# Cross-attention and gated feed-forward kernel: the last microseconds in another order, the last group's products in float32 side by side, and the early tiles' gates on the vector engine

## The edit

The fourth group's transposed hidden state is kept in float32, and its query and uncertainty products are one float32 pass each; the query products and slot products of two tiles go to different columns or rows of the array. The low parts of the hidden state and the 5 keep-warm products go away. The gate array of the early tiles is made by VectorE, five operations before its Tanh and three behind it (weight and bias of the gate are taken into the Tanh). GpSimd makes only two bases of gates and 5 additions of gated tiles, plus the residual of one tile. VectorE finishes 7 early tiles and the last group's 4, ScalarE and GpSimd 5 early ones. The Ln table is loaded by a dummy call ahead of the tail and the Tanh table by another behind the logarithm. Uncertainty, gelu and learned part of the fourth group are done for four tiles at once in place of two times two. The up projections get other banks, and all engines' orders and that of the stores are new.

```diff
+        late_query = spare[3][:, 0:PAIR]
+        late_hT = spare[2 * NG - 1]
...
-        SHARED = [t for pair in PAIRS[0:4] for t in pair]
-        FINISHED = [*PAIRS[4], *range(TILES - TPG, TILES), *PAIRS[5]]
+        L = TILES - TPG
+        BY_VECTOR = [*PAIRS[0], PAIRS[1][1], PAIRS[3][0], PAIRS[4][0], PAIRS[3][1], PAIRS[4][1], L + 1, L, L + 2, L + 3]
+        BY_SCALAR = [PAIRS[1][0], *PAIRS[2], *PAIRS[5]]
+        V, S = BY_VECTOR, BY_SCALAR
+        STORES = [(V, 0), (V, 1), (V, 2), (S, 0), (V, 3), (S, 1), (S, 2), (V, 4), (V, 5), (V, 6), (S, 3), (S, 4),
+                  (V, 7), (V, 9)]
...
+        pv_both = stack.enter_context(nc.psum_tensor("pv_ps", [P, 2, GROUP], F32))
+        out_both = stack.enter_context(nc.psum_tensor("out_ps", [P, 2, HID], F32))
+        pv_ps, out_ps = ([both[:, i, :] for i in range(2)] for both in (pv_both, out_both))
+        pair_banks = ((proj_ps[0], proj_ps[1]), (pv_ps[0], pv_ps[1]), (pv_ps[0], pv_ps[1]),
+                      (proj_ps[0], out_ps[0]), (score_ps[0], score_ps[1]), (pv_ps[0], pv_ps[1]))
+        late_banks = (out_ps[0], score_ps[1], proj_ps[0], score_ps[0])
+        bank_of = dict((t, bank) for pair, banks in zip(PAIRS, pair_banks) for t, bank in zip(pair, banks))
+        bank_of.update((L + p, late_banks[p]) for p in range(TPG))
...
-            HIGH = [(a, 0, c) for a in range(2) for c in range(KC)]
-            LOW = [(0, 1, c) for c in range(KC)]
...
-            def late_products(out_ap, f, n, half, terms):
-                for a, b, c in terms:
-                    pe.wait_ge(hT_lo if b else hT_ok, DONE_TILES + 2 * half + c // 2 + 1)
...
-                                            xt(cT, g, b, c, half * PAIR, PAIR),
-                                            start=(a, b, c) == HIGH[0], stop=(a, b, c) == LOW[-1])
+            def late_query_products(half):
+                pe.wait_ge(hT_ok, DONE_TILES + 2 * half + 2)
+                for c in range(KC):
+                    for i in range(2):
+                        at = c * GROUP + half * PAIR + i * P
+                        last = nc.tensor.matmul(score_ps[1][i * BOT:(i + 1) * BOT, half * P:(half + 1) * P],
+                                                fw[:, F_Q + c * BOT:F_Q + (c + 1) * BOT], late_hT[:, at:at + P],
+                                                start=c == 0, stop=c == KC - 1)
+                last.then_inc(query_ps, 1)
+            def late_uncertainty(half):
+                for c in range(KC):
+                    at = c * GROUP + half * PAIR
+                    last = nc.tensor.matmul(score_ps[0][:, half * PAIR:(half + 1) * PAIR],
+                                            fw[:, F_U1 + c * UNC:F_U1 + (c + 1) * UNC], late_hT[:, at:at + PAIR],
+                                            start=c == 0, stop=c == KC - 1)
                 return last
-            def late_query(half, terms):
-                return late_products(score_ps[1][half * BOT:(half + 1) * BOT, 0:PAIR], F_Q, BOT, half, terms)
...
+            def late_slots(half, banks):
...
                 for i in range(2):
-                    last = nc.tensor.matmul(pv_ps[half][:, i * PAIR:(i + 1) * PAIR], queryT[rows, i * P:(i + 1) * P],
+                    rows = slice(i * BOT, (i + 1) * BOT)
+                    last = nc.tensor.matmul(banks[i][:, 0:PAIR], late_query[rows, half * P:(half + 1) * P],
                                             keys_m[rows, :], start=True, stop=True)
                 last.then_inc(slot_ps, 1)
...
             pe.wait_ge(a_lo, 2 * BODIES)
             late_hidden(0, pv_ps)
-            learned_part(g - 1, score_ps[0])
-            transpose_weights(g - 1, proj_ps[0])
-            late_query(0, HIGH)
-            pe.wait_ge(learned_ok, g)
-            late_uncertainty(0, HIGH)
-            late_query(0, LOW).then_inc(query_ps, 1)
-            late_uncertainty(0, LOW).then_inc(unc_ps, 1)
-            keep_warm(HOLD_TAIL, proj_ps[1])
+            pe.wait_ge(logit_ok, 2 * g)
+            pe.wait_ge(route_ok, 2 * g)
+            learned_part(g - 1, proj_ps[1])
+            late_query_products(0)
+            pe.wait_ge(z_ok, g)
+            late_uncertainty(0)
             pe.wait_ge(lv_ok, 1)
-            nc.tensor.matmul(proj_ps[1][:, 0:1], ones_m[:, :], lvs[:, 0:1], start=True, stop=True).then_inc(mean_ps, 1)
-            late_slots(0)
+            nc.tensor.matmul(proj_ps[0][:, 0:1], ones_m[:, :], lvs[:, 0:1], start=True, stop=True).then_inc(mean_ps, 1)
+            late_slots(0, pv_ps)
             pe.wait_ge(o_added, TPG * BODIES)
             late_hidden(1, out_ps)
-            slot_down(g - 1, proj_ps[0])
-            late_query(1, HIGH)
-            late_query(1, LOW).then_inc(query_ps, 1)
-            late_slots(1)
-            late_uncertainty(1, HIGH)
-            late_uncertainty(1, LOW).then_inc(unc_ps, 1)
             pe.wait_ge(up_lo, 1)
             pe.wait_ge(down_lo, NG - 2)
-            early_up(0, out_ps)
             pe.wait_ge(mean_ok, 1)
+            pe.wait_ge(learned_ok, g)
+            early_up(0)
+            late_query_products(1)
+            pe.wait_ge(logit_ok, DONE_PAIRS + 1)
+            early_up(1)
+            late_slots(1, out_ps)
+            late_uncertainty(1).then_inc(unc_ps, 1)
+            pe.wait_ge(result, 2)
+            transpose_weights(g - 1, proj_ps[1])
+            pe.wait_ge(gated, 1)
+            pe.wait_ge(result, 3)
+            early_up(2)
+            pe.wait_ge(logit_ok, DONE_PAIRS + 2)
+            pe.wait_ge(route_ok, DONE_PAIRS + 2)
+            early_up(3)
+            slot_down(g - 1, proj_ps[1])
+            pe.wait_ge(z_ok, DONE + 1)
             pe.wait_ge(down_lo, NG - 1)
-            early_up(1, proj_ps)
-            late_transpose(0)
-            late_learned(0)
-            late_down(0)
-            pe.wait_ge(gated, 2)
-            early_up(2, out_ps)
-            late_transpose(1)
-            late_learned(1)
-            late_down(1)
-            pe.wait_ge(gated, 4)
-            early_up(3, proj_ps)
-            pe.wait_ge(gated, 6)
-            late_up_projection(0, out_ps)
-            late_up_projection(1, pv_ps)
-            pe.wait_ge(gated, 8)
-            early_up(4, proj_ps)
-            pe.wait_ge(result, 2)
-            early_up(5, proj_ps)
+            early_up(4)
+            pe.wait_ge(gated, 3)
+            early_up(5)
+            late_transpose(0, proj_ps[1])
+            late_transpose(1, out_ps[1])
+            late_learned(proj_ps[0])
+            late_down(0, proj_ps[1])
+            late_down(1, out_ps[1])
+            pe.wait_ge(result, 7)
+            pe.wait_ge(learned_ok, DONE + 1)
+            late_up_projection(0)
+            late_up_projection(1)
         @block.scalar
...
+            nc.scalar.activation(table[:, 0:1], ones_m[:, 0:1], ACT.Ln)
...
-                act.wait_ge(up_ps, k + 1)
...
-                    nc.scalar.activation(aux[t // TPG][:, t % TPG * HID:(t % TPG + 1) * HID], bank[:, :],
+                for i in which:
+                    t = BY_SCALAR[i]
+                    act.wait_ge(up_ps, 1 + next(k for k, pair in enumerate(PAIRS) if t in pair))
+                    nc.scalar.activation(aux[t // TPG][:, t % TPG * HID:(t % TPG + 1) * HID], bank_of[t][:, :],
...
+            def gate_function(tiles, done):
+                nc.scalar.activation(gate[:, tiles], gate[:, tiles], ACT.Tanh, scale=half_w, bias=half_bias).then_inc(done, 1)
+            act.wait_ge(h_pow, DONE + 1)
+            act.wait_ge(h_shift, 2)
+            nc.scalar.activation(xn[:, 1, :], x_res[:, TPG * g + 1, :], ACT.Identity,
+                                 bias=shift_h[:, 1:2], scale=rstd[:, 1:2]).then_inc(h_ok, 1)
             late_hidden_copy(0, pv_ps)
-            learned_function(g - 1, score_ps[0])
+            late_query_copy(0)
             act.wait_ge(h_var, NG - 1)
             act.wait_ge(h_sq, DONE + 2)
             nc.scalar.activation(log_var[:, :], hvar[:, :], ACT.Ln, bias=1.0, accum_out=lvs[:, 0:1]).then_inc(lv_ok, 1)
-            weights_copy(g - 1, proj_ps[0])
-            late_query_copy(0)
-            late_uncertainty_copy(0)
+            nc.scalar.activation(table[:, 1:2], ones_m[:, 0:1], ACT.Tanh)
+            learned_function(g - 1, proj_ps[1])
+            late_residual((2,))
+            late_hidden_copy(1, out_ps)
+            act.wait_ge(early_arg, 1)
+            gate_function(EARLY, early_tanh)
+            late_residual((3,))
+            late_query_copy(1)
+            late_slot_function(0)
+            gate_tiles((0,))
+            late_uncertainty_copy()
+            uncertainty_square(g)
+            weights_copy(g - 1, proj_ps[1])
+            gate_tiles((1,))
+            down_copy(g - 1, proj_ps[1])
+            gate_tiles((2,))
+            gelu_function(g)
+            late_slot_function(1)
+            gate_tiles((3, 4))
+            late_weights_copy(0, proj_ps[1])
+            late_learned_function(proj_ps[0])
+            late_weights_copy(1, out_ps[1])
```

(207 more changed lines are left out.)

99 lines of the change are left out of this document (31 added, 68 removed).

## The program it belongs to

```python
query = h @ Wq.T                                       # 512 -> 64
scores = (query @ Wr.T) @ (aux_keys @ Wr.T).T / sqrt(RDIM) + log_rel     # 128 slots
attn = query . aux_keys[top 8 of scores] / sqrt(BOT) + log_rel[top 8]
aux_out = softmax(attn) @ aux_values[top 8] @ Wvd.T @ Wvu.T              # -> 32 -> 512
log_var = log1p(var(h))
learned = gelu(h @ Wu1.T + bu1) @ Wu2.T + bu2
u = clip(0.5 * log_var / (mean(log_var) + 1e-6) + 2.5 * sigmoid(learned), 0, 5)
gate = sigmoid(gate_w1 * clip((u - 0.5) / 1.5, 0, 1) + gate_bias); gate = 0 where gate < 0.05
x = x + h + gate * aux_out
```

## The kernel as it stood

| | us |
|---|---|
| median of 3 runs | 1073.31 (1073.08 to 1074.12) |
| profiled execution, its own time | 1073.65 |
| its span in the trace | 1071.8 |
| PE busy | 1038.8 (97%) |
| DVE busy | 872.4 (81%) |
| ACT busy | 390.5 (36%) |
| POOL busy | 460.7 (43%) |

### One profiled run, no edit

One profiled execution on the slowest core, in us unless ns is written; L12 is line 12 of the kernel. 1 busy time (PEld: TensorE's weight loads), 2 busy tenths in 40 slices (PEclk: granted clock), 3 DMA queues, 4 the chain that ended last, 5 costly groups with the idle time before them and its releaser, 6 DMA issues.

```text
span 1071.8 us, 18911 instructions
## 1 busy us (share of the span) xinstructions
PE 1038.8 (97%) x7624; PEld 553.9 (52%) x7624; DVE 872.4 (81%) x1304; ACT 390.5 (36%) x698; POOL 460.7 (43%) x393
## 2 busy tenths in 40 slices
PE   8999999999999999999999999999999999999994
PEld 6555554455555554455555554455555545554551
DVE  6999887778878887778878787779788888888785
ACT  4565322333334322333333322333334233333554
POOL 4674444433344444433344434434333443543433
PEclk9999999999999999999999999999999999999995
DMA  9101201111111201111111101111120000000004
GB/s 370 61 26 55 70 21 45 46 46 38 43 36 45 69 21 46 46 45 40 41 35 46 45 21 45 46 45 44 61 82 22 20 21 11 11 21 21 20 2 157
DMA packets 45862, 53.25 MB, mean 50 GB/s; under 512 B 3792, under 2 KB 37200, under 8 KB 45136
## 3 DMA queue, kind: packets, MB, share of 16 engines
q1 hardware_dynamic: 44624, 50.27, 14.4%
q10 hardware_dynamic: 1152, 1.78, 0.5%
HBM read 47.58 MB, written 4.46 MB: 49 GB/s over the span
## 4 chain that ended last, share of the span: by engine, by line
PE 78%; DVE 13%; ACT 3%; issue 2%; DMA 2%; POOL 1%; ACTq 0%; SPq 0%; DVEq 0%
PE proj_ps L401 39%; PE out_ps L401 26%; PE score_ps L450 4%; PE pv_ps L472 4%; DVE rot_s L1510 3%; PE score_ps L458 2%; DVE rot_c L1515 2%; DVE rot_c L1507 2%; DVE attn L1476 1%; DMA m_u<-mask_t_dram 1%; DVE kT L1542 1%; DVE xT L1502 1%; DMA rden<-rden_d 1%; DVE x_res L1572 1%; PE pv_ps L401 1%
## 5 line engine op out<-in xcount | busy, mean ns | idle before, releaser
L401 PE MATMUL proj_ps<-xT,w 128*128 128x512 f16 x1524 | 350.6, 380 | 2.0 <-DVE rden L1510 1.1
L401 PE MATMUL out_ps<-w,attn 128*128 128x512 f16 x1536 | 351.8, 379 | 0.0
L401 PEld LDWEIGHTS out_ps<-w,attn 128*128 128x128 f16 x1536 | 149.8, 98 | 179.8 <-issue 1.6
L401 PEld LDWEIGHTS proj_ps<-xT,w 128*128 128x128 f16 x1524 | 141.8, 98 | 177.8 <-issue 18.4
L1305 POOL TENSOR_TENSOR qT<-rot_c,qT 128x512 f16<-128x512 f32 x128 | 148.4, 1159 | 145.0 <-ACT qT L937 145.0
L1507 DVE TENSOR_TENSOR rot_c<-proj_ps,cos_q 128x512 f32<-128x512 f32 x128 | 87.7, 686 | 125.5 <-PE proj_ps L401 125.3
L1510 DVE TENSOR_TENSOR rot_s<-proj_ps,sin_q 64x512 f32<-64x512 f32 x256 | 176.1, 688 | 3.4
L1351 POOL TENSOR_TENSOR e<-e,mask 128x512 f32<-128x512 f32 x64 | 81.2, 1291 | 218.3 <-ACT e L1062 218.3
L953 ACT CAST prob<-e 128x512 f16<-128x512 f32 x64 | 39.6, 618 | 336.7 <-POOL e L1356 336.7
L1356 POOL TENSOR_TENSOR e<-e,rden 128x512 f32<-128x512 f32 x64 | 81.9, 1280 | 178.5 <-DMA rden<-rden_d 178.4
L1515 DVE TENSOR_TENSOR rot_c<-rot_c,rot_s 128x512 f32<-128x512 f32 x155 | 142.3, 918 | 5.3
(11 more groups left out here) (260 smaller groups left out, 879.5 us busy)
## 6 DMA issues: line engine op xcount, KB each, us to landing
w_raw<-weights_dram SPq DMA_DIRECT2D x28, 640.0 KB, 4.0
rden<-rden_d SPq DMA_DIRECT2D x128, 128.0 KB, 2.9
out_dram<-x_res SPq DMA_DIRECT2D x14, 256.0 KB, 2.2
x_res<-x_dram SPq DMA_DIRECT2D x3, 1024.0 KB, 17.9
w<-weights_dram SPq DMA_DIRECT2D x2, 640.0 KB, 12.3
cT<-ctx_t_dram SPq DMA_DIRECT2D x4, 256.0 KB, 5.1
x_res<-x_dram ACTq DMA_DIRECT2D x4, 256.0 KB, 5.5
cT<-ctx_t_dram SPq DMA_DIRECT2D x1, 1024.0 KB, 12.9
```

What stands on the lines that cost most here:

```text
L401: last = nc.tensor.matmul(out_ap, a, b, start=i == 0, stop=i == len(terms) - 1)
```

## Timing with the edit

The edit saved 0.93% of the run time.

The changed kernel took 1063.66 us (median, 1062.74 to 1064.41) against 1073.5 before: ratio 0.9907, 95% interval 0.9890 to 0.9925, 9.8 us faster. The forecast was 1066.8 us.

The account below looks back on a forecast made before the run. The prediction took a chain between engines, not one engine, as the bound. The last finish was to come 6 to 9 us earlier, of which 6.5 were kept: 1073.3 - 6.5 = 1066.8 us, range 1063.5 to 1070.5.

Parts of the forecast that it names:

- The gates come 4 us earlier, and early finishes can then fill the waits: Early tiles' gates: some 3 us from a shorter chain, 1 from the mean; early finishing then fills VectorE's and ScalarE's waits.
- Four early additions leave the end, 2.8 us: Of VectorE's last eight additions, 0.7 us each, the four early ones no longer follow the last group's: 2.8 us.
- About 4 us of stores follow the last finish; that stays: End of the span: stores after VectorE's last addition take about 4 us and were expected not to change.
- 6 to 9: Us by which the last finish comes earlier, at about 1059 to 1062, following the new order with the forecast's prices.
- No saving in sum from float32: TensorE, each half's query and uncertainty products: 3.4 us in float32 against 3.1 in float16, but the query stops awaiting low parts.
- The low parts that leave VectorE: The second half's low parts of the hidden state leave VectorE, about 1.3 us.
- strongest other way: TensorE's clock halves early without keep-warm products, float32 products double, early finishes delay the last group: about 1075 us; slower 0.03.
- the discount: Of the 6 to 9 us expected at the last finish, only 6.5 were kept, for waits not seen.

## Review

### Why the prediction was right, and where its steps missed

**The outcome and its main cause.** The kernel became 9.8 us faster (1073.5 to 1063.66 us), where 6.5 were forecast; the time lies at the lower edge of the range of 1063.5 to 1070.5. The main cause is the new order of the tail. Counted from VectorE's last attention addition to the end of the span, the tail went from 40.8 to 30.5 us. With the new order but the last group's products in the old three float16 passes, and four empty products that held TensorE's clock, the tail was 31.5 us, so 9.3 of the 10.3 us need no float32. With the new order but the early tiles' gates on GpSimd as before it was 29.8 us. With the gates alone changed in the old order it was 40.5. "Order" is here all that was moved together: early finishes into VectorE's waits, the table loads ahead, the orders of engines, banks and stores, the uncertainty and gelu of four tiles at once, and the query products of two tiles side by side. Of these parts one was measured by itself: with three of the early finishes put back behind the last group's gates the tail grew by 3.0 us. The others are not divided.

**"The gates come 4 us earlier, and early finishes can then fill the waits."** The size was right: they come 4.6 us earlier, 1.7 from the mean and the rest from a chain of 2.84 us in place of 5.68; the forecast had 2.8 for that chain. The load of 1.28 us that stood inside it is gone; the Trainium skill (ScalarE: Activation LUTs, What ACT_TABLE_LOAD costs) has 1283 ns for a table load, and the trace agrees. But the worth of the step was not what the forecast built on. In the old order the gates 2.0 us earlier brought 0.3 us of tail and nothing in the median (ratio 0.9998, interval 0.9989 to 1.0008), as the first up projection and ScalarE's earlier work ended after them anyway. In the new order VectorE first uses them 2.0 us after it has made them (1040.81 against 1038.79). With these eight operations back on GpSimd in the new order the gates came at 9.3 us in place of 8.4, the tail was 0.7 us shorter and the median the same (1064.19 us): moving them to VectorE did not pay. That does not show that the new order could do without earlier gates. At 9.3 us VectorE already waited 0.30 us for them, before the change they came at 12.95, and no run has the new order with gates that late.

**"Four early additions leave the end, 2.8 us."** Right in mechanism, too small in size. From the last group's gates to the last finish the time fell from 7.4 to 3.55 us, 3.8 less. The four additions are 2.7 of it (0.67 from one to the next); the term that was left out is the wait ahead of the first of them for an up projection, 2.02 us before and 0.83 after, because that projection no longer waits for ScalarE to empty two banks behind the gates' Tanh. With three of the early finishes put back behind the gates, the tail grew by 3.0 us, their own 2.0, a wait of 1.56 us for the projection less the 0.83 that were waited there already, and 0.2 us for ScalarE, while the gates came no sooner for it.

**"About 4 us of stores follow the last finish; that stays."** This step failed: 3.97 us became 2.52. The step took the end as a constant; the traces show a queue. A tile is 256 KB, and the DMA engines moved some 380 GB/s when full, so a store takes about 0.69 us, as long as VectorE takes from one finish to the next (0.67). Before, the DMA engines lay idle up to about 1064.1 us and then moved ten tiles without a gap, up to 1071.0: the eight that VectorE finished from 1063.2 to 1067.83 us, and two of GpSimd's that were ready at 1061.6 and 1062.8 but whose stores were issued behind VectorE's first two. The last two stores took 3.6 us from issue to landing. After, only four tiles were left, moved from about 1057.3 to 1060.1 us as fast as they were finished, and a store landed in 2.1 us. The two additional stores in the same burst are 1.4 us by the rate, which fits the 1.45; no run moved them alone.

**The last group's gates come 5.0 us earlier (29.45 to 24.4 us of the tail).** The forecast had no term for this and took it, unnamed, into its "6 to 9". Of it 2.3 us are there when the second half's row maximum is ready (20.9 to 18.6). The other 2.7 come behind it: before, the second half's gelu argument, its Tanh, its gelu and a second set of learned products stood between the maximum and the gates; after, the arguments and the Tanh of all four tiles lie ahead of the maximum, and the gelu is done while ScalarE takes the exponentials. (Two tiles of early gating stand on ScalarE there in both kernels.) The runs don't divide these 2.7 us further.

**"No saving in sum from float32."** Right: put at 3.4 against 3.1 us for a half, measured 3.1 against 3.14. The small miss is the float32 product of 256 columns, 0.50 us each where four follow one another, in place of the 0.57 taken from the slot products. The low parts that leave VectorE were put at 1.3 us; with the clock held, going back to float16 cost 1.0 us. What the forecast had as its strongest other way, a clock that halves early, did not happen in the changed kernel: the granted clock was 1.00 until about 18 us into the tail, before and after alike, so the five products that kept TensorE warm were not missed. It did happen when the float16 passes were put back: TensorE stood idle for 1.05 us and in shorter waits ahead of it, the clock went from its 2.4 to its 1.2 GHz level, the uncertainty products took 2.74 us in place of 1.49, and the tail was 3.45 us longer; four empty products took 2.5 of that back. So a part of float32's worth is that no one waits for low parts. The Trainium skill (TensorE: Matmul & The Clock Gate, What's actually happening) describes a clock gate with just these two levels that follows how busy the array has lately been; the windows of this case agree.

**The sum and the discount.** The forecast had the last finish 6 to 9 us earlier by "following the new order", of which it wrote out only 2.8 us of finishes and 1.3 us of low parts. It kept 6.5 of them, to allow for "waits that I don't see". Counted from the last attention addition, the last finish came 8.9 us earlier, the upper end of that sum, and the stores, which were to stay as they were, gave 1.45 us more. So the discount went the wrong way, and that 1063.66 us still lies in the range, by 0.16 us, is luck.

### What to carry to other kernels

When the last stage waits on a chain between engines, look first for work that is ready early and is done late: the three 0.67 us finishes that were tried in both places were free in a wait ahead of the last gates, and behind them cost their full time and a wait for their banks. Before making a small chain faster, look at when its first user comes; in the old order gates made 2 us sooner brought nothing, as nobody waited for them. Price the stores behind the last result as a queue: if results come as fast as the DMA engines can store them, a shorter burst shortens the end as well, and a store that is ready early but issued late lengthens it.

### What the hardware showed that was not expected

The same VectorE operation took three times as long when GpSimd was adding. In the changed kernel, timeline:

```profile
1040.02 0.42 DVE L1880 TENSOR_TENSOR xT<-xT 128x256 f32<-128x256 f32 x1
...
1046.84 1.45 POOL L1456 TENSOR_TENSOR x_res<-x_res,cT 128x512 f32<-128x512 f32 x1
...
1047.20 1.37 DVE L1880 TENSOR_TENSOR xT<-xT 128x256 f32<-128x256 f32 x1
1048.61 0.42 DVE L1883 TENSOR_REDUCE row<-xT 128x2 f32<-128x256 f32 x1
```

Both inputs of L1880 are in SBUF; with GpSimd idle it takes 0.42 us, and beside GpSimd's addition 1.37, ending just after that addition (1048.29). The finishes, which read one input from PSUM, took the same 0.74 us beside GpSimd or not. The Trainium skill (SBUF — State Buffer, SBUF: two separate sides) says that of a VectorE operation with two SBUF inputs and a GpSimd operation that reads SBUF the one that starts first holds off the other for its whole instruction; the trace agrees: GpSimd's addition started first (1046.84 against 1047.20) and VectorE's operation ended late. The slowed operation stood on the chain to the last gates in both kernels (1.38 us before, 1.37 after).

TensorE's clock also came back within the tail: in the float16 kernel it read 0.50 from 1043 to 1049, while TensorE was busy without a gap, and 0.86 and then 1.00 in the two us after.
